# Input normalisation on POOL, a narrower keys-by-values product and a new order of transposes in an attention block

### What does this kernel compute?

```python
xn = layernorm(x)
# attention branch (its own layer norm comes first: a second normalisation of xn)
z  = ln(xn, ln1_w, ln1_b)
qk = silu(z @ Wqk.T + bqk);  v = silu(z @ Wv.T + bv);  gate = silu(z @ Wg.T + bg)
quad_q, lin_q, quad_k, lin_k = [rope(qk * gamma[i] + beta[i]) for i in range(4)]
attn = relu(quad_q @ quad_k.T / 64 + bias)**2        # in groups of 64 tokens
lin_kv = lin_k.T @ v / 256                           # per sequence, 32 x 256
attention = ln((gate * (attn @ v + lin_q @ lin_kv)) @ Wo.T + bo, ln2_w, ln2_b)
# feed-forward branch
xr, xk = mu * xn + (1 - mu) * xn_of_token_before     # with mu_r and mu_k
feed_forward = sigmoid(xr @ W_r.T) * (relu(xk @ W_k.T)**2 @ W_v.T)
out = x + attention + feed_forward
```

### What does the change do?

Four things change. Inputs are normalised by POOL's tensor_scalar (subtract the mean, multiply by the reciprocal root) and no longer by ScalarE, and the negated means and shifts disappear. Keys-by-values writes each half of 128 value columns on its own group of 32 partitions, where it wrote 256 columns on two groups; ScalarE then reads four pieces and writes the second copy from the first one in SBUF, and VectorE forms the low part in four pieces. The four stream transposes of the keys are split, two before xlo and two after it (in the first unit three and one). In the first slots POOL's residuals, squares and rotary input move ahead, and VectorE's output means move ahead of the loop.

```diff
+KV = NB * EC + 1
@@ POOL
-            def shifts(n):
+            def normalize(n):
                 pool.wait_ge(rstd_ready, n + 1)
-                if n >= 3:
-                    pool.wait_ge(xa_ready, NT * n)
-                pool.wait_ge(minus_ready, n - 1)
-                pool.tensor_tensor(shift[:], minus[n % 2][:], rstd[n % 2][:, 1, :], ALU.mult
-                                   ).then_inc(shift_ready, 1)
+                pool.wait_ge(xaT_done, n)
+                for t in range(NT):
+                    pool.tensor_scalar(xa[:, t, :], X[n % NX][:, t, :], mv[n % 2][:, t, 0:1],
+                                       rstd[n % 2][:, 1, t:t + 1], ALU.subtract, ALU.mult
+                                       ).then_inc(xa_ready, 1)
...
+            residuals(0)
             rstds(1)
             half_ratios(1)
             ratios(1)
             steps(0)
             pool.wait_ge(mix_ready, 2)
             low_queries(0, step_ready, 1)
+            squares(0)
+            rotary_inputs(1)
 
             for u in range(units):
                 if u + 2 < units:
...
                     rstd3s(u - 1)
                     residuals(u)
                 if u + 2 < units:
-                    shifts(u + 2)
                     half_ratios(u + 2)
+                    normalize(u + 2)
+                if u and u + 1 < units:
+                    rotary_inputs(u + 1)
                 if u + 1 < units:
-                    rotary_inputs(u + 1)
                     steps(u + 1)
                 if u + 2 < units:
                     ratios(u + 2)
-                squares(u)
-                if u == 0:
-                    residuals(0)
-                    pool.wait_ge(xb_ready, 1)
+                if u:
+                    squares(u)
                 if u + 1 < units:
-                    low_queries(u + 1, kact_ready, u + 1)
+                    if u:
+                        low_queries(u + 1, kact_ready, u + 1)
+                    else:
+                        low_queries(1, q_ready, 2)
                     rests(u)
@@ VectorE
             def variances(n):
                 dve.wait_ge(stats_ready, NT * (n + 1))
+                if n >= 2:
+                    dve.wait_ge(xa_ready, NT * (n - 1))
+                    dve.wait_ge(xn_ready, NT)
...
-                if n >= 2:
-                    if n >= 3:
-                        dve.wait_ge(shift_ready, n - 2)
-                    dve.tensor_scalar(minus[n % 2][:], mv[n % 2][:, :, 0], -1.0, None, ALU.mult
-                                      ).then_inc(minus_ready, 1)
...
             def low_kv(u):
                 for b in range(NB):
-                    dve.wait_ge(kvh_ready, NB * u + b + 1)
-                    dve.scalar_tensor_tensor(out=kvs[2 * QK:3 * QK, b, :],
-                                             in0=p_kv[2 * b * QK:(2 * b + 1) * QK, 0:E],
-                                             scalar=1.0 / SEQ, in1=kvs[0:QK, b, :].bitcast(F32),
-                                             op0=ALU.mult, op1=ALU.subtract).then_inc(kv_ready, 1)
+                    for c in range(EC):
+                        at = slice((EC * b + c) * QK, (EC * b + c + 1) * QK)
+                        wide = slice(c * P, (c + 1) * P)
+                        dve.wait_ge(kvh_ready, EC * (NB * u + b) + c + 1)
+                        dve.scalar_tensor_tensor(out=kvs[2 * QK:3 * QK, b, wide], in0=p_kv[at, 0:P],
+                                                 scalar=1.0 / SEQ, in1=kvs[0:QK, b, wide].bitcast(F32),
+                                                 op0=ALU.mult, op1=ALU.subtract).then_inc(kv_ready, 1)
...
             variances(1)
+            output_means()
...
-            linear_keys(0)
+            linear_keys(0, (0, 1, 2))
             mix(0)
 
             for u in range(units):
                 if u == 0:
                     low_part(1)
+                    linear_keys(0, (3,))
                     stats(2)
                     variances(2)
                     rescale(1)
-                    output_means()
                     low_kv(0)
                 else:
...
                     out_norm(u - 1)
-                    linear_keys(u)
+                    linear_keys(u, (0, 1))
                     if u + 1 < units:
                         low_part(u + 1)
+                    linear_keys(u, (2, 3))
+                    if u + 1 < units:
                         rescale(u + 1)
                     output(u - 1)
                     low_kv(u)
@@ ScalarE
-            def normalize(n):
-                act.wait_ge(shift_ready, n - 1)
-                act.wait_ge(xaT_done, n)
-                for t in range(NT):
-                    act.activation(xa[:, t, :], X[n % NX][:, t, :], ACT.Identity,
-                                   bias=shift[:, t:t + 1], scale=rstd[n % 2][:, 1, t:t + 1]
-                                   ).then_inc(xa_ready, 1)
...
                 for b in range(NB):
-                    act.activation(kvs[0:2 * QK, b, :], p_kv[2 * b * QK:2 * (b + 1) * QK, 0:E],
-                                   ACT.Identity, scale=1.0 / SEQ).then_inc(kvh_ready, 1)
+                    for c in range(EC):
+                        at = slice((EC * b + c) * QK, (EC * b + c + 1) * QK)
+                        act.activation(kvs[0:QK, b, c * P:(c + 1) * P], p_kv[at, 0:P], ACT.Identity,
+                                       scale=1.0 / SEQ).then_inc(kvh_ready, 1)
+                act.wait_ge(kvh_ready, NB * EC * (u + 1))
+                act.activation(kvs[QK:2 * QK, :, :], kvs[0:QK, :, :].bitcast(F32), ACT.Identity
+                               ).then_inc(kv_ready, 1)
...
-                if u + 2 < units:
-                    normalize(u + 2)
                 output_bias(u, [p_o] if u < final else p_last)
@@ TensorE
                 for t in range(2):
                     for b in range(NB):
-                        for r in (2 * b, 2 * b + 1):
-                            last = pe.matmul(p_kv[r * QK:(r + 1) * QK, 0:E], lk[:, 2 * b + t, :],
-                                             v[:, 2 * b + t, :], start=(t == 0), stop=(t == 1))
+                        for c in range(EC):
+                            last = pe.matmul(p_kv[(EC * b + c) * QK:(EC * b + c + 1) * QK, 0:P],
+                                             lk[:, 2 * b + t, :], v[:, 2 * b + t, c * P:(c + 1) * P],
+                                             start=(t == 0), stop=(t == 1))
```

More of the change, by code:

```diff
@@ L92, in block_kernel @@
         Q = [sb(f"Q{p}", [P, UNIT]) for p in range(2)]
-        minus = [sb(f"minus{p}", [P, NT]) for p in range(2)]
-        shift = sb("shift", [P, NT])
         xa = sb("xa", [P, NT, D])
@@ L176, in block_kernel @@
         q_ready, qT_ready = sem("q_ready"), sem("qT_ready")
-        minus_ready, shift_ready = sem("minus_ready"), sem("shift_ready")
         xn_ready, xnT_done = sem("xn_ready"), sem("xnT_done")
@@ L504, in mix, with linear_keys @@
                                          ).then_inc(mix_ready, 1)
[L506 to L510, removed]
+            def linear_keys(u, quarters):
+                if quarters[0] == 0:
+                    dve.wait_ge(heads_done, u + 1)
+                    if u:
+                        dve.wait_ge(kv_done, u)
                 by_token = p_heads[3 * QK:P, :].rearrange("p (t q j) -> p q t j", q=P // BLOCK, j=BLOCK)
-                for q4 in range(P // BLOCK):
+                for q4 in quarters:
                     dve.transpose(lk[q4 * BLOCK:(q4 + 1) * BLOCK, :, :], by_token[:, q4, :, :]
@@ L924, in rotary_heads @@
                 if n:
-                    pe.wait_ge(kv_ready, NB * n)
+                    pe.wait_ge(kv_ready, KV * n)
                 else:
@@ L998, in linear @@
                 pe.wait_ge(lq_copied, 16 * (u + 1))
-                pe.wait_ge(kv_ready, NB * (u + 1))
+                pe.wait_ge(kv_ready, KV * (u + 1))
                 for c in range(EC):
```

### What does the profiler show before the change?

One profiled execution on the slowest core, in us unless ns is written; L12 is line 12 of the kernel. 1 busy time (PEld: TensorE's weight loads), 2 busy tenths in 40 slices (PEclk: granted clock), 3 DMA queues, 4 the chain that ended last, 5 costly groups with the idle time before them and its releaser, 6 DMA issues.

```text
span 126.7 us, 2949 instructions
## 1 busy us (share of the span) xinstructions
PE 118.1 (93%) x934; PEld 92.1 (73%) x934; DVE 98.8 (78%) x325; ACT 93.2 (74%) x193; POOL 85.0 (67%) x101
## 2 busy tenths in 40 slices
PE   6999979999699999999999999999999999999950
PEld 2445856697487976798589968797679868986940
DVE  0597999799968898679957996889864986679673
ACT  1548868997588788896889788878889683978240
POOL 5276347999874995769594987499576638468061
PEclk9999999999999999999999999999999999999995
DMA  3998430024030430214020602030021102100202
GB/s 109 278 127 114 151 109 8 0 61 129 0 88 3 84 103 8 80 48 142 5 83 11 166 10 82 9 103 1 9 77 56 53 0 83 26 0 0 85 0 83
DMA packets 12208, 8.18 MB, mean 65 GB/s; under 512 B 2081, under 2 KB 10786, under 8 KB 12194
## 3 DMA queue, kind: packets, MB, share of 16 engines
q1 hardware_dynamic: 10672, 6.80, 20.9%
q10 hardware_dynamic: 1522, 1.20, 3.8%
HBM read 5.36 MB, written 2.11 MB: 59 GB/s over the span
## 4 chain that ended last, share of the span: by engine, by line
PE 75%; DVE 14%; issue 4%; POOL 3%; ACT 1%; DVEq 0%; POOLq 0%; ACTq 0%
PE ps L993 11%; PE ps L1023 10%; PE ps L985 6%; PE ps L906 5%; PE ps L868 4%; PE ps L964 4%; PE ps L1012 4%; PE ps L974 4%; PE ps L931 4%; PE ps L903 3%; PE ps L904 3%; PE ps L956 3%; PE ps L899 3%; PE ps L1002 3%; PE ps L943 2%
## 5 line engine op out<-in xcount | busy, mean ns | idle before, releaser
L343 POOL TENSOR_TENSOR lqs<-qb,lqs 32x512 fp32r<-32x512 f32 x8 | 10.5, 1309 | 13.0 <-ACT lqs L705 11.1
L993 PEld LDWEIGHTS ps<-a,v 128*128 128x128 f32 x128 | 14.9, 192 | 3.3 <-issue 3.3
L993 PE MATMUL ps<-a,v 128*128 128x128 f32 x128 | 16.4, 282 | 0.0
L1023 PE MATMUL ps<-wo,gated 128*128 128x128 f32 x128 | 15.7, 276 | 0.1
L332 POOL TENSOR_TENSOR Z<-s,cst 64x512 f32<-64x512 f32 x7 | 9.6, 1376 | 8.5 <-ACT s L693 8.5
L1023 PEld LDWEIGHTS ps<-wo,gated 128*128 128x128 f32 x128 | 14.9, 192 | 0.3 <-issue 0.3
L530 DVE TENSOR_TENSOR gated<-ps,g 128x512 f32<-128x512 f32 x14 | 9.0, 686 | 6.9 <-PE ps L1002 6.9
L366 POOL TENSOR_TENSOR rest<-ffn,xb 128x512 f32<-128x512 f32 x8 | 10.2, 1279 | 5.4 <-DVE ffn L538 4.5
L735 ACT ACTIVATE v<-ps 128x512 f32<-128x512 f32 x16 | 9.4, 595 | 6.0 <-PE ps L943 5.2
L295 POOL TENSOR_TENSOR rstd<-var,mhalf 128x8 f32<-128x8 f32 x7 | 11.6, 1656 | 2.8 <-DVE var L442 1.8
L903 PE MATMUL ps<-xhi,whi 128*128 128x512 f32 x24 | 12.9, 538 | 0.3 <-issue 0.3
(11 more groups left out here) (102 smaller groups left out, 313.8 us busy)
## 6 DMA issues: line engine op xcount, KB each, us to landing
X<-in_x SPq DMA_DIRECT2D x7, 256.0 KB, 4.0
Q<-ratio_rows SPq DMA_DIRECT2D x7, 256.0 KB, 3.4
out_y<-Y SPq DMA_DIRECT2D x7, 256.0 KB, 2.5
lqs<-lqs ACTq DMA_DIRECT2D x8, 64.0 KB, 1.9
ratio_rows<-qT SPq DMA_DIRECT2D x28, 0.5 KB
w<-in_weights SPq DMA_DIRECT2D x1, 320.0 KB, 10.9
w<-in_weights SPq DMA_DIRECT2D x1, 288.0 KB, 4.1
row<-in_rows ACTq DMA_DIRECT2D x1, 192.0 KB, 6.3
```

The costliest lines, as they stand in the source:

```text
L343: pool.tensor_tensor(lqs[QK:2 * QK, :], qb[0:QK, :], lqs[0:QK, :].bitcast(F32), ALU.subtract).then_inc(lq_ready, 1)
L993: pe.matmul(p_att[:, c, tile(t)], v[:, t, c * P:(c + 1) * P], a2[:, t, :], start=(t == 0), stop=False, skip_group_check=True)
L1023: last = pe.matmul(bank[:, tile(t)], gated[:, c, tile(t)], wo[:, c, :], start=False, stop=(c == EC - 1), skip_group_check=True)
```

### What were the times without the change?

| what | value |
|---|---|
| median of 3 runs | 128.84 us |
| the profiled execution's own time | 128.48 us |
| its span in the profile | 126.7 us |
| PE busy | 118.1 us (93%) |
| VectorE (DVE) busy | 98.8 us (78%) |
| ScalarE (ACT) busy | 93.2 us (74%) |
| POOL busy | 85.0 us (67%) |
| granted TensorE clock, mean | 0.99 |
| share of the chain that ended last | PE 75%, DVE 14%, issue 4%, POOL 3% |

### Faster or slower?

Slower: a run takes 9.8% more time than it did.

The change makes the kernel slower: 141.72 us median (140.56 to 141.93), a ratio of 1.098 to the kernel before, 95% interval 1.088 to 1.109. The forecast was 125.5 us, 122.8 to 129.2. (Ratios here leave disturbed executions out on both sides, so they are not exactly the ratios of the medians.)

The account below looks back on a forecast made before the run. TensorE was taken to set the time, about 13.7 us per unit; a net 0.25 to 0.45 us over seven units, 2.5 us, plus about 1 us from the first slots, gave 125.5 us, range 122.8 to 129.2.

Parts of the forecast that it names:

- Both gains named there: TensorE, per unit: keys-by-values streams half the columns, about 0.4 us less; third query/key product waits less for xlo, about 0.2 us.
- The strongest opposite case: POOL: a normalisation costs 0.9 us, four 3.6 us; Z sets the period near 14.8 us, kernel 135 us; slower given 0.12.
- First wrong step, the size of one term: POOL ahead of Z: a normalisation of 128 columns estimated at 0.55 us, four at 2.2 us.
- Second wrong step, where the excess goes: TensorE's rotary product: Z 0.7 us later, wanted 0.6 us earlier, leaving a wait of about 0.25 us per unit.
- Third wrong step, the first slots: First slots: POOL's squares and Z no longer queue behind the reciprocal roots, gaining about 1 us.
- Fourth wrong step, the net gain without POOL: TensorE: 0.6 us less per unit, some 4 us over seven units; 0.1 us allowed for kvs in more pieces.

### Why was the prediction wrong?

**The main cause.** The normalisation of the inputs on POOL makes the kernel slower: put alone into the kernel before, it gives 136.65 us, a ratio of 1.062 (1.052 to 1.073). The four normalisations of a unit take 3.35 us on POOL, and they stand in a ring of work over several engines that then takes 14.63 us per unit instead of 13.70. The first of them delays the first slots besides: 6.8 of the 11.9 us that the profiled execution of the changed kernel is longer are lost ahead of the third rotary product (both causes together), 5.1 us in the longer units behind it. The second cause is the output means, which VectorE now computes ahead of its first Z: with them put back, the changed kernel takes 137.54 us instead of 141.72 (2.5 us less, and not 4.2, between the profiled executions).

**What was right.** Before the change TensorE set the time. Both gains named there exist: keys-by-values fell from 1.07 to 0.64 us in a unit (0.4 us had been forecast), and the third query/key product now follows the second one 0.23 us after it instead of 0.37 (0.2 us had been forecast, 0.14 came). The strongest opposite case was also the right one in kind: POOL's Z setting the period, at 14.8 us per unit and 135 us in all, if a normalisation cost 0.9 us. It cost 0.80 us (median) to 0.84 us (mean), and a unit took 14.65 us; the total of 141.7 us is higher by what the first slots lost, which that case didn't have.

**First wrong step, the size of one term; it turned the sign.** The prediction drew a line from a tensor_scalar of 32 columns (368 ns) to 128 columns with the slope of a 512-column tensor_tensor, some 2 ns per column, and got 0.55 us, so 2.2 us for four. Measured are 3.35 us for four. From 32 to 128 columns the instruction grew by about 476 ns (841 less 365), 5 ns per column; but the short one has one operation and one scalar per partition, the long one two of each. Neither row bore the slope. VectorE does the same operation at the same size in 0.34 us. The Trainium skill, GPSIMD Engine Reference, section Engine selection, calls POOL's one-input elementwise work "roughly line-rate" beside VectorE; this trace doesn't agree, with 0.84 against 0.34 us.

**Second wrong step, where the excess goes; a small one.** The prediction priced POOL's lateness as a wait of 0.25 us ahead of the rotary product, taken out of TensorE's gain. But POOL is in a ring: the rotary product's result goes back over three copies on ScalarE to POOL's lqs (the low part of the linear queries), and from there through rest (a sum that the output needs) and the reciprocal roots to the next normalisation. What POOL exceeds the room in the ring by comes back in every round, and TensorE's gain is no slack for it. In the kernel before, Z ended at 64.49 us, and the rotary product started 1.08 us later:

```profile
65.57 1.02 PE L931 MATMUL ps<-Z,heads 128*128 128x512 f32 x2
```

In the changed kernel that way takes 0.14 us (Z ends at 74.05 us, the product starts at 74.19). So the room was 1.29 us ahead of Z, 0.94 us behind it and the 0.20 us of the shift, 2.43 us in all, and 3.35 us exceed it by 0.92 us. Measured is 0.93 us more per unit (14.63 against 13.70), although TensorE's wait ahead of the rotary product shows as only 0.75 us. Yet the prediction's own sum would have had most of it from the right price: with 3.35 us, Z comes 1.86 us later, TensorE wants it 0.6 us earlier, and 1.08 us of this was free; a wait of 1.38 us, less the gain of 0.6, is a loss of some 0.8 us per unit. Both sums are estimates, worked out from these rows after the result.

**Third wrong step, the first slots.** A gain of about 1 us was forecast from POOL's squares and Z, which no longer stand behind the reciprocal roots there; 6.8 us were lost up to the third rotary product, more than in all units behind it. The output means wait 2.81 us for weights that are still being loaded, ahead of the first Z, and the first normalisation on POOL (3.13 us) stands ahead of the step and the ratios, so that VectorE waits 3.75 us for q (the ratios) and TensorE 3.28 us for xlo (the low part of the transposed input). In the kernel before with POOL normalising alone, the second rotary product came 2.6 us later, and the way from it to the third took 17.06 us instead of 14.93. Where the means were to stand, the prediction did not look up when their weights arrive.

**Fourth wrong step, the net gain without POOL.** The prediction let the 0.6 us per unit on TensorE count but for 0.1 us. With the normalisation and the output means put back and POOL's Z held behind VectorE's Y, the kernel took 129.35 us, a ratio of 1.005 (1.001 to 1.009) to before: nothing is left of it. VectorE makes the low part of kvs, the scaled result of keys-by-values, in four pieces in 1.25 us (0.87 in two), works without a gap up to it, and in a unit in the middle of the kernel TensorE waits 0.41 us for it. There the gain on TensorE ended in a wait for VectorE.

**What no step had.** VectorE's Y (the output tiles, four in a unit) collides with POOL's Z when Z comes early. With the normalisation back on ScalarE, alone or with the output means, the kernel got slower than the change (149.4 and 149.5 us): two of the four Y took 1.40 and 1.12 us instead of 0.34, each until 0.15 us after a POOL instruction ended, kvs came late, and a unit took 17.02 us. One wait that puts Z behind Y gave 129.35 us. In the changed kernel POOL's long normalisation kept Z away from Y, so this cost was hidden by the one that replaced it. The Trainium skill, SBUF — State Buffer, section SBUF: two separate sides, says that a VectorE instruction with two SBUF inputs and a POOL instruction that reads SBUF exclude each other for a whole instruction; the trace agrees for POOL's tensor_tensor. For POOL's tensor_scalar it agrees only in part: beside the normalisation of the changed kernel the same Y took 0.34 to 0.37 us (0.54 us once), but the normalisation that started beside Y took 0.92 to 1.01 us instead of 0.79, and one that started beside VectorE's xk, with the normalisation moved behind the squares, took 1.94 us.

**What stays open.** That the split transposes are what moves Z onto Y was not tried alone. It rests on the timelines: s, from which Z is made, starts 0.07 us after the first Y in the kernel before, and 0.25 us ahead of it with the split and the narrower product.

### What carries over to other kernels?

Before work is moved to an engine with idle time, follow that engine's order once round: if its output comes back to it through other engines, the waits along that way are all the room there is, and every excess lengthens each round. Take the price of the moved instruction from a row of the same form and size on that engine, and give a price put together from two other forms a range as wide as its worst case. When undoing one part makes a changed kernel slower still, the part was hiding another cost: put that part alone into the kernel before, too.

### What did the runs show of the hardware that was not expected?

- POOL's tensor_scalar with two operations takes 0.80 us (median) for 128 x 128 in float32; VectorE takes 0.34 us (median) for the same, and ScalarE took 0.48 us for its form of it before the change.
- A VectorE instruction with two SBUF inputs (Y, 128 x 128) that starts beside a POOL tensor_tensor ended 0.15 us after that one: 1.40 and 1.12 us instead of 0.34. In the changed kernel xk, 128 x 512, takes 1.37 us (median) instead of 0.71, with POOL's squares beside it. Beside POOL's tensor_scalar Y is hardly held (0.34 to 0.37 us, 0.54 us once); there POOL's instruction is the longer one, 0.92 to 1.01 us beside Y and up to 1.94 us beside xk and xr, instead of 0.79.
- After 2.10 us in which TensorE did nothing, the granted clock of the next 4.50 us was 0.62; in it, from 73.0 to 76.0 us, it was 0.50, which is 1.2 GHz, and from 77.0 us 1.00 again, 2.4 GHz. The stretch before the wait had 1.00. Around two other long waits it fell as well: in the changed kernel TensorE waited 3.28 us for xlo up to 39.58 us, and the granted clock was 1.00 up to 41.0 us and 0.56 to 0.59 from there to 45.0 us; in the kernel before with POOL normalising alone it waited 3.20 us for Z up to 25.86 us, and the clock was 0.50 from 25.0 to 30.0 us. After the waits of 0.36 and 0.75 us in a unit of the changed kernel it stayed at 1.00.
